# Moving the bias addition of the last layer from VectorE to GpSimd

## The edit

The stage `bias` moves from the VectorE program to the GpSimd program, at the same places of the list, with the same operands, the same waits on the parts, and the same semaphore for `eO` to wait on. GpSimd waits once, ahead of its first `bias`, for the load of the bias rows.

```diff
                     nc.gpsimd.tensor_tensor(out=rstd[int(stage[0][-1]) - 1][:, some], in0=var[:, some],
                                             in1=minus_half[:, some],
                                             op=ALU.pow).then_inc(S["rstd_ready"], 1)
+                elif stage[0] == "bias":
+                    b0, nb = stage[1:]
+
+                    for name, at in made(seg, n, k, b0, nb, "split", "lo"):
+                        pool.wait_ge(S[name], at)
+                    if seg is segments[2] and not any(s[0] == "bias" for s in seg.stages[:k]):
+                        pool.wait_ge(post_loaded, POST_LOADS)
+                    nc.gpsimd.tensor_tensor(out=xn[:, b0:b0 + nb, :], in0=xn[:, b0:b0 + nb, :],
+                                            in1=bl1_rows[:, :].unsqueeze(1).broadcast_to([T, nb, D]),
+                                            op=ALU.add).then_inc(S["r_ready"], 1)
...
-                elif kind == "bias":
-                    b0, nb = stage[1:]
-
-                    for name, at in made(seg, n, k, b0, nb, "split", "lo"):
-                        dve.wait_ge(S[name], at)
-                    nc.vector.tensor_tensor(out=xn[:, b0:b0 + nb, :], in0=xn[:, b0:b0 + nb, :],
-                                            in1=bl1_rows[:, :].unsqueeze(1).broadcast_to([T, nb, D]),
-                                            op=ALU.add).then_inc(S["r_ready"], 1)
```

## The computation

```python
def _L1_gnn_ref(x, W, adj, bias):
    ...
    h = jnp.einsum('bjf,kfo->kbjo', x, W)
    out = jnp.einsum('ij,bjo->bio', adj_0, h[0]) + jnp.einsum('ij,bjo->bio', adj_1, h[1]) + jnp.einsum('ij,bjo->bio', adj_2, h[2])
    return out + bias[None, None, :]
x = _layernorm(x + _L0_gnn_ref(x, adj, ...), axis=-1)
x = _layernorm(x + _L1_gnn_ref(x, L1_gnn_W, adj, L1_gnn_bias), axis=-1)
return x
```

## The kernel as it stood

| | |
|---|---|
| median of 3 runs | 819.06 us (818.5 to 819.32) |
| profiled execution | 817.86 us, span 816.1 us |
| TensorE (PE) busy | 760.7 us, 93% |
| VectorE (DVE) busy | 643.7 us, 79% |
| ScalarE (ACT) busy | 558.9 us, 68% |
| GpSimd (POOL) busy | 54.5 us, 7% |
| mean granted TensorE clock | 0.977 of full speed |

### Its profile

How to read it: one execution, slowest core, us unless ns; L and a number is a source line. 1 busy time by engine, 2 the same in 40 slices (tenths; PEclk the granted TensorE clock), 3 DMA queues, 4 the chain that set the end, 5 groups by cost and what they waited for, 6 DMA issues and landing times.

```text
span 816.1 us, 15758 instructions
## 1 busy us (share of the span) xinstructions
PE 760.7 (93%) x5280; PEld 592.2 (73%) x5280; DVE 643.7 (79%) x1507; ACT 558.9 (68%) x1153; POOL 54.5 (7%) x32
## 2 busy tenths in 40 slices
PE   8998999998999979999799997999999999699956
PEld 6655975797568965789657896478975798368856
DVE  3687798875988768887688776897798878877786
ACT  1865677657686576856768576775787659694744
POOL 0000001010010101001010010100101000100122
PEclk9999999999999999999999999999999999999969
DMA  7200020001200012000120001200020001100011
GB/s 223 103 1 1 2 104 1 1 2 53 104 0 0 0 52 103 0 0 0 52 103 0 0 0 53 103 0 0 0 104 1 1 2 53 53 0 2 1 52 52
DMA packets 7256, 28.23 MB, mean 35 GB/s; under 512 B 1057, under 2 KB 1953, under 8 KB 5281
## 3 DMA queue, kind: packets, MB, share of 16 engines
q1 hardware_dynamic: 7200, 27.61, 9.4%
HBM read 19.22 MB, written 8.39 MB: 34 GB/s over the span
## 4 chain that ended last, share of the span: by engine, by line
PE 57%; DVE 23%; ACT 10%; issue 8%; DMA 1%; POOL 1%; DVEq 0%; SPq 0%; POOLq 0%; ACTq 0%
PE ps L902 10%; PE ps L928 6%; PE ps L929 6%; PE ps L930 6%; ACT gate L549 5%; PE ps L940 4%; PE ps L942 4%; PE ps L941 4%; DVE h_new L780 4%; PE ps L867 3%; PE ps L858 3%; PE ps L890 3%; PE ps L892 3%; PE ps L891 3%; DVE cell L759 3%
## 5 line engine op out<-in xcount | busy, mean ns | idle before, releaser
L549 ACT ACTIVATE gate<-ps,gate_bias 128x256 f32<-128x256 f32 (+2 forms) x624 | 304.3, 562 | 61.5 <-PE ps L942 29.9
L557 ACT ACTIVATE tanh_c<-cell 128x256 f32<-128x256 f32 (+2 forms) x176 | 90.1, 512 | 127.3 <-DVE cell L759 66.6
L928 PE MATMUL ps<-h_hi,wih_hi 128*128 128x256 f16 (+2 forms) x528 | 163.7, 310 | 12.1 <-DVE h_lo L789 10.2
L929 PE MATMUL ps<-h_lo,wih_hi 128*128 128x256 f16 (+2 forms) x528 | 162.9, 309 | 0.0
L930 PE MATMUL ps<-h_hi,wih_lo 128*128 128x256 f16 (+2 forms) x528 | 162.8, 308 | 0.0
L780 DVE TENSOR_TENSOR h_new<-gate,tanh_c 128x256 f32<-128x256 f32 (+2 forms) x176 | 95.3, 542 | 62.3 <-ACT tanh_c L557 61.7
L940 PE MATMUL ps<-prev_hi,whh_hi 128*128 128x256 f16 (+2 forms) x384 | 115.9, 302 | 5.7 <-DVE prev_lo L789 5.7
L941 PE MATMUL ps<-prev_lo,whh_hi 128*128 128x256 f16 (+2 forms) x384 | 115.8, 301 | 0.0
L942 PE MATMUL ps<-prev_hi,whh_lo 128*128 128x256 f16 (+2 forms) x384 | 115.8, 301 | 0.0
L502 POOL TENSOR_TENSOR rstd<-var,minus_half 128x16 f32<-128x16 f32 (+1 forms) x22 | 53.0, 2409 | 755.8 <-DVE var L630 755.8
L902 PE MATMUL ps<-wl_sb,zk 128*128 128x128 f32 x768 | 89.5, 275 | 0.0
(11 more groups left out here) (83 smaller groups left out, 1260.3 us busy)
## 6 DMA issues: line engine op xcount, KB each, us to landing
xg<-x SPq DMA_DIRECT2D x16, 512.0 KB, 4.7
xr<-x SPq DMA_DIRECT2D x8, 1024.0 KB, 6.6
out<-v SPq DMA_DIRECT2D x7, 1024.0 KB, 4.8
wih_sb<-w_ih SPq DMA_DIRECT2D x4, 256.0 KB, 5.8
whh_sb<-w_hh SPq DMA_DIRECT2D x3, 256.0 KB, 7.1
out<-v SPq DMA_DIRECT2D x1, 512.0 KB, 2.6
out<-v SPq DMA_DIRECT2D x2, 256.0 KB, 2.0
wl_sb<-w_l SPq DMA_DIRECT2D x1, 192.0 KB, 5.7
```

The costliest lines, as they stand in the source:

```text
L549: nc.scalar.activation(gate[unit][g][:, 0:w], ps[:, seg.banks[k][j], 0:w], ACT.Tanh if g == GG else ACT.Sigmoid, bias=gate_bias[:, p - 1, ...
L557: nc.scalar.activation(tanh_c[unit][:, 0:w], cell[unit][:, 0:w], ACT.Tanh).then_inc(S["tanhc"], 1)
L928: nc.tensor.matmul(o, w_hi[:, g, :], x_hi, start=True, stop=False)
L929: nc.tensor.matmul(o, w_hi[:, g, :], x_lo, start=False, stop=False)
```

## A guess before measuring

The prediction took TensorE to bound the turns and the order of GpSimd's queue to count in the epilogue. It summed 819.06 + 0 for the turns + 1.1 for the epilogue to about 820.2 us, range 818.7 to 822.2.

## On the chip

Slower: a run takes 3.0% more time than it did.

The changed kernel takes 842.89 us (median of 4 runs, 842.49 to 843.99) against 818.78 us for the kernel before on the same chip (818.08 to 819.32). The ratio is 1.0297, 95% interval 1.0279 to 1.0315: 24.1 us slower. The profiled execution has a span of 840.8 us (816.1 before).

A forecast was written before the change was run, and what follows sets the result against it.

The forecast's parts named there:

- The turns gain nothing from freeing VectorE of 2.35 us each: Seven turns: TensorE bounds them and isn't waiting, so taking 2.35 us a turn from VectorE counts as 0 gain.
- Nor do the turns lose: Turns: additions would end at 452.21, before their sum is read at 456.87, with GpSimd idle there; loss 0.
- The epilogue's 1.1 us: Epilogue: additions of samples 8 to 15 queue behind two rstd powers on GpSimd, so the sum starts 1.1 us late.
- my likeliest case: Epilogue: GpSimd's addition takes twice VectorE's time, 2.58 us, so the sum at 806.11 starts 1.1 us late.
- The strongest way to the other side: Turns: the chain of gates leans on VectorE more than shown; each of seven turns gains 0.5 us, giving 816.7 us.
- The chances: Whole kernel: faster 0.07, within 0.2% 0.54, slower 0.39.

## Looking back

### Why the prediction was wrong

The kernel became 24.1 us slower where 1.1 us was forecast. The main cause: while GpSimd runs one of these additions, an instruction of VectorE with two inputs in SBUF, or a cast, that comes up beside it is held until the addition ends. In each of the seven turns this struck two instructions in the LSTM's chain of gates, the product `cell` (0.50 us, with the hold 2.22) and the cast `prev_hi` (0.33 us, with the hold 2.36). TensorE's wait for the operand behind that cast rose from 5.7 to 20.1 us over the span, and its mean granted clock fell from 0.977 to 0.967. When GpSimd made such additions on a spare tile beside an otherwise unchanged kernel, with nobody reading them, the time was 841.13 us against 818.86, a loss of 22.3 us. When the real additions were kept on GpSimd but begun only after the operand for TensorE was made, the time was 820.01, the wait 5.7 us and the clock 0.977.

Point by point:

- **The turns gain nothing from freeing VectorE of 2.35 us each: held, as far as the runs go.** In the kernel before TensorE was busy for every microsecond from 3.9 us ahead of the two additions until 17.8 us behind them. With the 2.35 us still spent and GpSimd adding as well, the seven turns took 681.6 us in the trace, against 681.0 in the changed kernel. No run frees VectorE without a hold in its place, so a small gain without holds isn't ruled out.
- **"Nor do the turns lose": this is the step that failed.** I looked for a loss only in the sums that come later, at their reader, and found room. The sums did come in time. But I took GpSimd, idle there, for an engine that works beside VectorE without touching it, and gave no reason for that. The powers that GpSimd made in the kernel before don't show the trait: beside each of the 14 powers of 16 columns VectorE's instructions kept their lengths, and so they did after the change, as the rows below show. By the traces the turns lost 24.0 us. In 14.1 of them TensorE was idle, mostly in its wait for the held operand. The other 9.9 are longer busy time for the same matmuls, at a lower granted clock. That the clock goes with the holds is shown by the runs (0.968 with the additions on a spare tile, 0.977 with the additions moved behind the operand); why TensorE's low stretches got longer is open.
- **I also gave no thought to when GpSimd would start.** VectorE, walking its own list, made both additions in one piece behind the operand for TensorE. GpSimd had been idle for 16.54 and 5.92 us and began each within 0.1 us of the end of the parts it waited for. So the two began 8.3 us apart, the first on top of a product of the chain and the second on top of the cast ahead of that operand.
- **The epilogue's 1.1 us, for the pair of additions that GpSimd can begin only behind two powers: right.** The pair of 512 columns took 2.49 us (my likeliest case was 2.58, twice VectorE's time), the sum that reads them began 1.0 us late, and the epilogue alone on GpSimd cost 1.7 us in the median, 0.4 to 2.4 by the interval of its ratio, 0.8 by the changed kernel's trace. The epilogue's third addition I had left out; it held one short instruction of VectorE for 2.33 us in place of 0.16, and no time is seen to be lost by it. The Trainium skill, GPSIMD Engine Reference, section 3.1, has 4497 against 2293 ns for an fp32 add of 2048 columns, and this trace agrees with the ratio: 2.37 against 1.22 us for 1024.
- **The strongest way to the other side that I named, a gain of 0.5 us a turn, did not occur.** The chances put 0.39 on slower, for the epilogue's price alone, so that the time did move this way says nothing for my account of the turns; the range ended at 822.2 us for the same reason.

VectorE (first fence) and GpSimd (second) around such a power, timeline of the changed kernel:

```profile
431.32 0.69 DVE L782 TENSOR_TENSOR h_new<-gate,tanh_c 128x512 f32<-128x512 f32 x1
432.05 0.43 DVE L789 CAST prev_hi<-h_new 128x512 f16<-128x512 f32 x1
432.51 0.69 DVE L791 TENSOR_TENSOR prev_lo<-h_new,prev_hi 128x512 f16<-128x512 f32 x1
```

```profile
431.39 3.38 POOL L502 TENSOR_TENSOR rstd<-var,minus_half 128x16 f32<-128x16 f32 x1 [40.24 <-DVE var L640]
```

The Trainium skill, SBUF — State Buffer, section "SBUF: two separate sides", states the mechanism: VectorE and GpSimd share one pair of ports by an exclusive lock, taken for a whole instruction by whichever starts first, against VectorE instructions with two SBUF inputs or in a two-port mode. The additions of 1024 columns in the turns agree: the held instructions end 0.2 to 0.4 us after the addition, and with pieces of 128 columns each hold shrinks to 0.1 to 0.3 us. The powers, with two SBUF inputs of 16 columns and 3.38 us long, held nothing for their whole length, so for them the measurement decides against it. By that rule the turns would have been given a hold of up to 2.4 us for each addition, an estimate from the measured 2.37 us; applied to the trace before the fact it would have pointed at the right step.

### What to carry to other kernels

Moving elementwise work from VectorE to an idle GpSimd isn't free even where the result is in no hurry. Every GpSimd addition of 1024 columns that met a product or a cast of VectorE here held it until the addition's end, so price such an instruction as a hold of up to its own length on what VectorE comes to next, and find out which instruction that is. If it is a link that TensorE waits for, tie GpSimd's start to the end of that link, or cut the instruction into short pieces; here this won back 22.9 and 20.6 of 24.1 us. Neither made the kernel faster than it was before the change (820.01 and 822.34 us against 818.86): where TensorE is never idle behind the work that leaves VectorE, ask first what freeing VectorE can buy.

### What the hardware showed that I had not expected

- The hold seems to work both ways. GpSimd's addition that was issued at 459.60, inside VectorE's `h_new` (459.44 to 459.94), took 2.54 us; the one that had VectorE idle at its start took 2.37. With the additions begun later the lengths changed places: the first, issued inside a product of VectorE, took 2.54 us and the second, with VectorE idle, 2.36. That the extra 0.17 us is GpSimd waiting for VectorE is my reading; no run sets out to test it.
- GpSimd's power of 16 columns (3.38 us) holds nothing, while each addition of 1024 columns (2.37 us) holds the VectorE product or cast that comes up beside it, 14 of 14 in the turns.
- Holds that idle TensorE cost more than the idle time. In the turns TensorE idled for 14.1 us more and was busy for 9.9 us more with the same 4402 matmuls (632.2 us in place of 622.3), at a lower mean granted clock. With the additions on the spare tile it was busy for 632.3 us.
- Eight additions of 128 columns take 4.52 us on GpSimd, with VectorE at work beside them, against 2.37 us for one of 1024.
